# A fourth size, 320 columns, for the spare chunk of a mixture-of-experts layer

### What is the reference?

```python
logits = jnp.clip(xf @ Wr, -CLAMP, CLAMP)
top_v, top_i = jax.lax.top_k(logits, K)          # K = 2
...
kept = pos < cap                                 # places past the capacity are dropped
xe = jnp.zeros((E, cap + 1, D), x.dtype).at[experts, pos_safe].set(xf[tokens])[:, :cap]
h = jax.nn.silu(jnp.einsum('ecd,edf->ecf', xe, W1)) * jnp.einsum('ecd,edf->ecf', xe, W3)
ye = jnp.einsum('ecf,efd->ecd', h, W2)
yp = ye[experts, jnp.minimum(pos_safe, cap - 1)]
out = jnp.zeros((T, D), x.dtype).at[tokens].add(wk[:, None] * yp)
```

### What does the change do?

A size of 320 columns is added for the spare chunk: an expert with 1153 to 1216 tokens takes it. Its third result tile has 64 tokens, so counts of tiles are rounded up, and the last tile's matmuls, copy and store are cut to its 64 tokens.

```diff
-    SIZES = [0, 256, 384]
+    SIZES = [0, 256, 320, 384]
...
+    def tiles(n):
+        return -(-n // P)
...
         pair = 1 if c == SPARE and n == 2 * P else 2
-        return [list(range(t, min(t + pair, n // P))) for t in range(0, n // P, pair)]
+        return [list(range(t, min(t + pair, tiles(n)))) for t in range(0, tiles(n), pair)]
...
# ScalarE, results
-                            more_places = CHUNKS[c][1] // P - t if t == n // P - 1 else 1
+                            more_places = CHUNKS[c][1] // P - t if t == tiles(n) - 1 else 1
                             act.wait_ge(y_done, place + 1)
-                            act.activation(ys[u][:, t - together[0], :], p_y[t % 2], ACT.Copy)\
+                            m = min(P, n - t * P)
+                            act.activation(ys[u][0:m, t - together[0], :], p_y[t % 2][0:m, :], ACT.Copy)\
                                .then_inc(ys_ready, more_places)
                         act.wait_ge(ys_ready, place + more_places)
-                        dst = slots[bass.ds(e * CAP + CHUNKS[c][0] + together[0] * P, len(together) * P), :]
-                        act.dma_start(dst.rearrange("(t p) d -> p t d", p=P), ys[u][:, 0:len(together), :])\
+                        m = min(P, n - together[0] * P)
+                        dst = slots[bass.ds(e * CAP + CHUNKS[c][0] + together[0] * P, len(together) * m), :]
+                        act.dma_start(dst.rearrange("(t p) d -> p t d", p=m), ys[u][0:m, 0:len(together), :])\
                            .then_inc(stored[u], 16)
...
# TensorE, results
-                    for t in range(n // P):
+                    for t in range(tiles(n)):
+                        m = min(P, n - t * P)
...
-                            ts = slice(t * P, (t + 1) * P)
-                            mm = three(p_y[t % 2], (act_h[:, f, ts], act_l[:, f, ts]),
+                            ts = slice(t * P, t * P + m)
+                            mm = three(p_y[t % 2][0:m, :], (act_h[:, f, ts], act_l[:, f, ts]),
                                        (w2_use[:, f, 0, :], w2_use[:, f, 1, :]), f == 0, f == KF - 1)
...
-                        mm.then_inc(y_done, CHUNKS[c][1] // P - t if t == n // P - 1 else 1)
+                        mm.then_inc(y_done, CHUNKS[c][1] // P - t if t == tiles(n) - 1 else 1)
```

### What did one profiled run look like?

How to read it: one execution, slowest core, us unless ns; L and a number is a source line. 1 busy time by engine, 2 the same in 40 slices (tenths; PEclk the granted TensorE clock), 3 DMA queues, 4 the chain that set the end, 5 groups by cost and what they waited for, 6 DMA issues and landing times. The chain is left out here.

```text
span 813.7 us, 12307 instructions
## 1 busy us (share of the span) xinstructions
PE 704.0 (87%) x4282; PEld 642.6 (79%) x4285; DVE 373.5 (46%) x805; ACT 277.0 (34%) x588; POOL 314.5 (39%) x252
## 2 busy tenths in 40 slices
PE   2897996636999999999999999999999999998900
PEld 1456886636989998998999989889998998997800
DVE  7869775521342642363353242542533263246732
ACT  3635562321333332333343343242333333343300
POOL 5515177766300720045036000900910063057874
PEclk9599996677999999999999999999999999999955
DMA  7970022326145513365463156455504455454365
GB/s 255 419 286 1 15 104 99 121 89 212 63 180 165 193 44 122 136 222 201 151 219 116 46 199 206 142 210 188 176 0 168 155 189 210 148 156 121 97 219 168
DMA packets 55954, 126.30 MB, mean 155 GB/s; under 512 B 6419, under 2 KB 34457, under 8 KB 54396
## 3 DMA queue, kind: packets, MB, share of 16 engines
q1 hardware_dynamic: 40572, 100.64, 34.6%
q0 software_dynamic: 6144, 16.62, 6.6%
q10 hardware_dynamic: 9216, 8.78, 3.2%
HBM read 50.30 MB, written 31.85 MB: 101 GB/s over the span
## 5 line engine op out<-in xcount | busy, mean ns | idle before, releaser
L1325 DVE TENSOR_TENSOR hm<-sg,ps 128x384 f32<-128x384 f32 (+2 forms) x160 | 96.1, 601 | 311.5 <-ACT sg L750 310.3
L543 POOL CAST w_next<-stage 128x1024 fp32r<-128x1024 f32 x42 | 48.2, 1147 | 345.5 <-DMA stage<-in_L_ffn_W_dram 345.5
L750 ACT ACTIVATE sg<-ps 128x384 f32<-128x384 f32 (+2 forms) x160 | 84.7, 529 | 242.6 <-PE ps L958 242.6
L956 PE MATMUL ps<-w_use,act_h 128*128 128x256 f32 x536 | 155.4, 290 | 6.2 <-DVE act_l L1316 6.2
L957 PE MATMUL ps<-w_use,act_h 128*128 128x256 f32 x536 | 152.3, 284 | 0.0
L958 PE MATMUL ps<-w_use,act_l 128*128 128x256 f32 x536 | 152.2, 284 | 0.0
L956 PE MATMUL ps<-xl_short,w_use 128*128 128x384 f32 (+1 forms) x384 | 128.4, 334 | 3.4 <-DVE xl_short L1273 2.4
L958 PE MATMUL ps<-xh_short,w_use 128*128 128x384 f32 (+1 forms) x384 | 127.9, 333 | 2.5 <-issue 2.5
L957 PE MATMUL ps<-xh_short,w_use 128*128 128x384 f32 (+1 forms) x384 | 127.9, 333 | 0.0
L1316 DVE TENSOR_TENSOR act_l<-hm,act_h 128x384 fp32r<-128x384 f32 (+2 forms) x160 | 122.4, 768 | 1.6
L956 PEld LDWEIGHTS ps<-w_use,act_h 128*128 128x128 f32 x536 | 103.4, 193 | 8.5 <-issue 8.2
(11 more groups left out here) (199 smaller groups left out, 873.6 us busy)
## 6 DMA issues: line engine op xcount, KB each, us to landing
w_use<-w_next SPq DMA_DIRECT2D x56, 512.0 KB, 2.9
stage<-in_L_ffn_W_dram SPq DMA_DIRECT2D x48, 512.0 KB, 8.7
w_use<-w_next SPq DMA_DIRECT2D x7, 2048.0 KB, 9.2
expert_slots<-zeros SPq DMA_DIRECT2D x1, 10240.0 KB, 40.8
expert_slots<-ys ACTq DMA_DIRECT2D x27, 256.0 KB, 11.1
rows_short<-expert_slots SPq DMA_DIRECT2D x17, 384.0 KB, 4.2
xs<-in_x_dram SPq DMA_DIRECT2D x4, 1024.0 KB, 11.4
rows_long<-expert_slots SPq DMA_DIRECT2D x8, 512.0 KB, 4.8
```

The costliest lines, as they stand in the source:

```text
L543: pool.tensor_copy(hi, src).then_inc(w_hi, 1)
L750: act.activation(sg[f % 2][:, 0:n], p_g[f % 2][:, 0:n], ACT.Silu).then_inc(sg_ready, 1)
L956: pe.matmul(o, ah, bl, start=first, stop=False)
L1325: dve.tensor_tensor(hm[f % 2][:, 0:n], sg[f % 2][:, 0:n], p_u[f % 2][:, 0:n], ALU.mult)\
```

### How long did it take before?

| | before |
|---|---|
| time, median of 3 runs (lowest, highest) | 818.16 us (812.19, 820.17) |
| profiled execution: time, span | 815.51 us, 813.7 us |
| TensorE matmuls busy, share of the span | 704.0 us, 87% |
| VectorE / ScalarE / GpSimd busy | 373.5 / 277.0 / 314.5 us |
| indirect transfers (queue of the scatters and gathers) | 6144 packets, 16.62 MB |
| waits of TensorE between 190 and 760 us, all of them | 6.2 + 2.6 + 2.5 + 1.8 + 0.2 us |

### What was predicted before the run?

The prediction took TensorE to bound the kernel where the change acts. One expert's 2.6 us saved less 1.5 us for branch and jump left about 1 us: 817 us, range 811 to 823 us.

### What happened to the run time?

New time over old: 1.0096, so slower.

The changed kernel takes 824.74 us in the median (818.57 to 826.84, 11 runs), beside 816.03 us for the kernel before (11 runs). The ratio is 1.0096, with a 95% interval from 1.0076 to 1.0115: the kernel became about 1% slower. The profiled execution took 824.33 us, its span is 822.4 us.

The account below looks back on a forecast made before the run.

Parts of the forecast that it names:

- TensorE bounds the kernel in this loop: Loop over experts: TensorE's matmuls follow each other almost without a gap, and the elementwise engines keep up.
- an expert saves about 2.6 us in its hidden steps: Spare chunk: 96 matmuls at about 0.147 us for 320 columns instead of 0.173 us for 384, about 2.6 us saved.
- The result tiles, predicted to save nothing: Third result tile of 64 tokens: no TensorE time saved, since the 256 moving columns stay; its smaller store is off the path.
- one expert changes size: Of three experts at 384 columns, one dropping to 320 was held likeliest, none or two possible.
- The reading of 153 missing rows: Indirect traffic about 153 rows short of 128 full transfers, read as rows dropped over capacity: at least one expert stays at 384.
- the branch and the jump cost about 1.5 us: Entry to the 320-column body: a deeper branch and a jump, counted at about half the possible loss, 1.5 us.
- The gap of 2.54 us: 256-column body entered by a jump: gap after its first matmuls, then slower matmuls; the same at 320 would eat the gain.
- The slow side: Longer code makes each of eight passes meet a 2.54 us refill: 20.3 us, time 838 us; slower by over 1%, chance 0.08.
- the 1% held likeliest: Whole kernel: time within 1% of the kernel before, chance 0.87; faster by over 1% had 0.05.

### Why was the prediction wrong?

The kernel became 1% slower because TensorE's loop code, with one more body, no longer stayed in its instruction store from pass to pass: loads of 16 KB instruction blocks rose from 10 to 29, TensorE stood still around them and ran at half clock after two of its waits. That the added code, and not the work, is the cause was shown by adding the code without the work, a second copy of the old 384-column body on TensorE (29 loads, 2% slower), and by doing the work with less code, one copy of the result tiles for all sizes (11 loads, 0.5% faster than before).

- That TensorE bounds the kernel in this loop: right. Between passes it hardly waits, and what it lost or saved moved the last store ahead of the gathers by the same amount, 8.24 us against a span 8.7 us longer.
- That an expert saves about 2.6 us in its hidden steps: right. An undisturbed spare chunk took 16.65 us for 96 matmuls over 384 columns and 14.08 us over 320, 2.57 us less. The result tiles, predicted to save nothing, gave 0.28 us more (8.48 instead of 8.76 us).
- That one expert changes size: wrong, two did; the saving was 2 x 2.85 = 5.7 us. The reading of 153 missing rows as rows over capacity only allowed that at least one would stay; one did stay, and no run shows what those rows are.
- That the branch and the jump cost about 1.5 us for the body entered: this is the step that failed. The gap of 2.54 us in the first expert of the kernel before was read as the price of entering a body by a jump, paid once for each. It goes with a first load: a load on queue 8 began at 201.06 us, inside that gap, in the kernel before no block is loaded after 242 us, and four experts jump over both bodies without a load. With one copy of the result tiles the 320-column body, entered by a jump as well, showed no gap. In the changed kernel the price was that of a round of eight or nine blocks, spread over the rest of that expert and the whole of the next. The second round cost 10.0 us: 5.0 in the body itself (3.23 us of stall, 1.5 us lost at half clock, the rest around the stall; 19.11 us where 14.08 were due), 2.6 us at the next expert's first chunk, and 2.4 us at its result tiles, where TensorE waited 1.8 us for the low half of the values, which VectorE writes, instead of 0.7 us in the kernel before, and then ran 3.4 us at half clock. The first round, at whose first load TensorE did not stop, cost 2.5 us.
- The sum as measured: -5.7 us saved, +2.5 and +10.0 us for the two rounds, +1.6 us at the start and in the first two passes, gives +8.4 us; the timeline shows +8.25 us at the end of the loop.
- The slow side was named with a mechanism close to the true one, refills from longer code, but at one refill in each of eight passes, 20 us, and with a chance of 8%. Nothing in that sum asked whether the loop's code, which had fitted, would still fit. That the measured 1% stayed within the 1% held likeliest is luck: the sign is the other one, and the cost of the new body, 12.5 us for two rounds, outweighed twice the saving that had been counted on.

The trace of before had the evidence: the profile's row of queue 8 with ten packets of 16 KB, for a TensorE program whose loop runs eight times. Ten blocks in all, and none after the first pass, mean that the loop stays in the store. The Trainium skill says in "Runtime: NRT & Kernel Launch", section "Instruction fetch mechanics", that TensorE's instruction memory has 128 KiB, 2048 instructions, refilled in blocks of 16 KiB. The traces agree with the block size (0.48 MB in 29). By that page of the Trainium skill the loop grows, as an estimate with two instructions to a matmul and some 50 to 65 others, from about 1437 instructions (5.6 blocks) to 1784 (7.0 blocks, which touch eight if the loop starts inside one). That is no more than the eight blocks of the store, so the page's size alone doesn't tell that the loop is lost; the runs do, with 740 matmuls held (11 loads) and 860 not (21 to 38). The same section of the Trainium skill says that a taken branch out of a window of two blocks forces a fetch. The kernel before doesn't bear that out for TensorE: it jumps over two bodies in four passes and loads nothing.

What stays open is why the body that stands first starts no round and the second does. The loads are known by time, not by address, so that a round loads old blocks again is read from their number and not seen. If it is the length that decides, the limit lies between 740 and 860 matmuls. But length and jump were not varied apart: the way into the second body led over 168 matmuls wherever rounds came and over 96 where none did. A long jump alone starts no round, since in the kernel after the third and the eighth expert jump over all three bodies, 480 matmuls, and no load follows; that it needs the long loop besides is argued, not shown. The nearest case in a short loop is the first expert of the kernel before, which jumps over 168 matmuls to its 256 columns and starts no round, but in the first pass, where the blocks are new anyway.

### What carries over to other kernels?

Before adding a specialised body to a loop on TensorE, count the matmuls in the loop's code and read the packets of the instruction queue: if they equal the program's blocks once, the loop is held, and the question is whether it will still be held with the new body, which need not even be entered to spoil it (a copy that no expert took, in front of the body in use, cost 3%). If the bodies can't be shortened, their order counts: with the 320-column body in front of the 384-column one there was one round instead of two, and the kernel was 0.3% slower than before instead of 1%, with an interval that reaches 0. Specialise the part that gains and share the rest: with one copy of the result tiles for all sizes the same 320 columns made the kernel 0.5% faster instead of 1% slower. A gap that the trace shows in the first pass alone can be a first load, as here, and not the price of each entry.

### What did the runs show of the hardware?

- In the loop of 860 matmuls the loads came in rounds: each round was eight or nine blocks, 0.13 to 0.15 MB, over the rest of one expert and the next, 76 to 91 us, and then next to nothing until the next entry into the second body. The loss comes with the number of rounds and not in proportion to the code: 10.0 us for the second round of the kernel after, 9.7 us for each of three where the copy was never taken (29.1 us), but 2.5 us for the first round of the kernel after, at whose first load TensorE did not stop.
- Not every load stalls: beside the seventeen loads of the two rounds in the kernel after stand only three waits of over 1 us for issue, at the sixth expert's body (3.23 us) and at two expert starts (1.49 and 1.86 us).
- A stall of 3.23 us was followed, 1.3 us after its end, by 3.4 us at a granted clock of 0.50, which cost 1.5 us more (13 matmuls in 3.44 us instead of 13 x 0.147 us). A wait of 1.82 us that ended at 673.58 us was followed by 3.4 us at 0.50 too, in which 16 matmuls took 3.37 us instead of 16 x 0.12 us, 1.5 us more. But a wait as long that ended at 517.86 us in the same run was not: the granted clock stayed at 1.00.
